# Selective scan: a ring of its own for raw delta, exp over two steps, another order of waits, and sums in halves

### What is the reference?

```python
def step(h, inp):
    u_i, d_i, b_i, c_i = inp
    dA = jnp.exp(d_i[..., None] * A)
    h = h * dA + (d_i * u_i)[..., None] * b_i[:, None, :]
    y = jnp.einsum('gdn,gn->gd', h, c_i)
    return (h, y)
h0 = jnp.zeros((u.shape[0], u.shape[1], A.shape[1]), u.dtype)
_, ys = jax.lax.scan(step, h0, (u_t, d_t, B_t, C_t))
```

### What was edited?

Raw delta gets a ring of its own. SP loads into it as soon as POOL has scaled the slot's former block; POOL now waits until DVE is done with the decay slot, and writes the scaled values there. ACT's exponential takes two steps at once, and DVE waits for it every second step. DVE waits for PE's sum first and ACT's copy last. PE's sum of a chunk over four steps, formerly one piece, becomes two pieces of two directions each, put at other places between the additions.

```diff
--- before.py
+++ after.py
@@ -18,8 +18,8 @@
 BLK=8; RING=4; STEPS=BLK*RING; Y_BLK=16
 DECAY_SCALE=2.0**30; A_LOG_MOST=86.0
 QUAD=4; COLS=32; HRING=16
-Y_STEPS=(5,7,9,11)
-PIECES=((1,0,0,5),(2,1,1,6),(3,2,2,7))
+Y_STEPS=(5,7,9,11); EXP_PART=2
+PIECES=((1,0,0,0,5),(1,2,0,1,5),(2,1,1,0,6),(3,0,1,1,7),(3,2,2,0,7),(0,1,2,1,8))
 
 CHUNK_LO=(0,43,86,DH); NCH=len(CHUNK_LO)-1; CE=43
 
@@ -33,7 +33,7 @@
         def sb(name,shape,dt=F32): return ctx.enter_context(nc.sbuf_tensor("ss_"+name,shape,dt))
         def ps(name): return ctx.enter_context(nc.psum_tensor("ss_"+name,[128,512],F32))
         def sem(name): return ctx.enter_context(nc.semaphore("ss_"+name))
-        decay=sb("decay",[128,RING,BLK*DH])
+        delta=sb("delta",[128,RING,BLK*DH]); decay=sb("decay",[128,RING,BLK*DH])
         drive=sb("drive",[128,RING,BLK*DIRS*DH],BF16)
         bstream=sb("bstream",[TROWS,N_STATE,STEPS],BF16)
         bdiag=sb("bdiag",[128,RING,BLK,N_STATE,GROUPS],BF16)
@@ -89,8 +89,8 @@
                 sp.dma_start(bstream[:,:,:], bterm_d[:,:,bass.ds(i*STEPS,STEPS)]).then_inc(b_in,16)
                 for q in range(RING):
 
-                    wait(sp, decayed[-1], at(i,first,STEPS,(q-RING+1)*BLK))
-                    sp.dma_start(decay[:,q,:], delta_d[:, :, bass.ds((i*STEPS+q*BLK)*DH,BLK*DH)]).then_inc(delta_in[q],16)
+                    wait(sp, scaled, at(i,first,RING,q-RING+1))
+                    sp.dma_start(delta[:,q,:], delta_d[:, :, bass.ds((i*STEPS+q*BLK)*DH,BLK*DH)]).then_inc(delta_in[q],16)
                     if first: sp.wait_ge(drive_zero,q+1)
                     if not first: sp.wait_ge(added[-1], i*STEPS+(q-RING+1)*BLK+2)
                     row=0
@@ -140,9 +140,10 @@
 
             def body(i, first):
                 for q in range(RING):
-                    d=decay[:,q,:].rearrange("p (t d) -> p t d",d=DH)
+                    def steps(x): return x[:,q,:].rearrange("p (t d) -> p t d",d=DH)
+                    wait(pool, decayed[-1], at(i,first,STEPS,(q-RING+1)*BLK))
                     pool.wait_ge(delta_in[q], i*16+16)
-                    pool.tensor_tensor(d,d,neg_a[:,:].unsqueeze(1).broadcast_to((128,BLK,DH)),ALU.mult).then_inc(scaled,1)
+                    pool.tensor_tensor(steps(decay),steps(delta),neg_a[:,:].unsqueeze(1).broadcast_to((128,BLK,DH)),ALU.mult).then_inc(scaled,1)
                     drive_columns(i,first,q)
                     if q%2==1: sum_columns(i,first,q//2)
             body(0,True)
@@ -154,7 +155,7 @@
             act.activation(neg_a[:,:],alog_s[:,:],ACT.Exp).then_inc(a_exp,1)
             def exps(i,q,t):
 
-                d=decay[:,q%RING,t*DH:(t+1)*DH]
+                d=decay[:,q%RING,t*DH:(t+EXP_PART)*DH]
                 if t==0: act.wait_ge(scaled,i*RING+q+1)
                 act.activation(d,d,ACT.Exp,scale=DECAY_SCALE).then_inc(decay_ready,1)
             def copy(i,first,s,c):
@@ -168,8 +169,8 @@
                     for c in range(NCH):
                         if first and s==0: continue
                         copy(i,first,s,c)
-                    if not (first is None and q==RING-1): exps(i,q+1,t)
-            for t in range(BLK): exps(0,0,t)
+                    if t%EXP_PART==EXP_PART-1 and not (first is None and q==RING-1): exps(i,q+1,t-EXP_PART+1)
+            for t in range(0,BLK,EXP_PART): exps(0,0,t)
             body(0,True)
             with act.Fori(1,BODIES-1) as i: body(i,False)
             body(BODIES-1,None)
@@ -196,9 +197,9 @@
                 for s in range(STEPS):
                     q=s//BLK; t=s%BLK
                     for c in range(NCH):
-                        if c==0: dve.wait_ge(decay_ready, i*STEPS+s+1)
+                        if s%EXP_PART==0 and c==0: dve.wait_ge(decay_ready, i*(STEPS//EXP_PART)+s//EXP_PART+1)
+                        dve.wait_ge(added[c], i*STEPS+s+2)
                         wait(dve, copied[c], at(i,first,STEPS,s-1))
-                        dve.wait_ge(added[c], i*STEPS+s+2)
                         a=decay[:,q,t*DH+CHUNK_LO[c]:t*DH+CHUNK_LO[c+1]].unsqueeze(1).broadcast_to((128,DIRS,width(c)))
                         op=dve.tensor_tensor(split(state[c][s%2],c),a,split(state[c][(s-1)%2],c),ALU.mult)
                         op.then_inc(decayed[c],1)
@@ -215,17 +216,19 @@
             for c in range(NCH):
                 for j in range(2):
                     pe.matmul(state[c][j][:,0:HC],zero_w[:,:],zero_x[:,:],start=True,stop=True,skip_group_check=True).then_inc(added[c],1)
-            def sum_chunk(i,first,m,c):
+            def sum_piece(i,first,m,c,half):
 
                 b=m//Y_QUADS; a=m%Y_QUADS
-                wait(pe, copied[c], at(i,first,STEPS,(m+1)*QUAD))
-                if a==0 and c==0:
-                    wait(pe, cd_ready, at(i,first,Y_BODY,b+1))
-                    wait(pe, y_ready, at(i,first,Y_BODY*len(Y_STEPS),(b-1)*len(Y_STEPS)))
+                if half==0:
+                    wait(pe, copied[c], at(i,first,STEPS,(m+1)*QUAD))
+                    if a==0 and c==0:
+                        wait(pe, cd_ready, at(i,first,Y_BODY,b+1))
+                        wait(pe, y_ready, at(i,first,Y_BODY*len(Y_STEPS),(b-1)*len(Y_STEPS)))
+                k=slice(half*DIRS//2,(half+1)*DIRS//2)
                 for r in range(QUAD):
                     at0=a*(DIAG-GROUPS)+r*COLS
-                    op=pe.matmul(of_chunk(ybank[b%2][r*COLS:(r+1)*COLS,:],c),cdiag[:,b%2,at0:at0+COLS],split(hcopy[:,c,(m*QUAD+r)%HRING,:],c),start=(a==0 and c==0),stop=(a==Y_QUADS-1),skip_group_check=True)
-                op.then_inc(summed[c],1)
+                    op=pe.matmul(of_chunk(ybank[b%2][r*COLS:(r+1)*COLS,:],c)[:,k,:],cdiag[:,b%2,at0:at0+COLS],split(hcopy[:,c,(m*QUAD+r)%HRING,:],c)[:,k,:],start=(a==0 and c==0 and half==0),stop=(a==Y_QUADS-1),skip_group_check=True)
+                if half==1: op.then_inc(summed[c],1)
             def body(i,first):
                 for s in range(STEPS):
                     q=s//BLK; t=s%BLK
@@ -238,12 +241,13 @@
                             rows=slice(r*COLS,(r+1)*COLS)
                             op=pe.matmul(split(state[c][s%2][rows,:],c),bdiag[:,q,t].rearrange("p n g -> p (n g)")[:,rows],of_chunk(drive[:,q,t*DIRS*DH:(t+1)*DIRS*DH],c),start=False,stop=True,skip_group_check=True)
                         op.then_inc(added[c],1)
-                        for step,after,chunk,lag in PIECES:
+                        for step,after,chunk,half,lag in PIECES:
                             if (s%QUAD,c)==(step,after) and not (first and s<lag):
-                                sum_chunk(i,first,(s-lag)//QUAD,chunk)
+                                sum_piece(i,first,(s-lag)//QUAD,chunk,half)
             body(0,True)
             with pe.Fori(1,BODIES) as i: body(i,False)
-            for c in range(NCH): sum_chunk(BODIES-1,None,QUADS-1,c)
+            last=[(m,c,half) for m in (QUADS-2,QUADS-1) for _,_,c,half,lag in PIECES if m*QUAD+lag>=STEPS]
+            for m,c,half in last: sum_piece(BODIES-1,None,m,c,half)
         return None
 
 IMG=64; TOK=IMG*IMG; CH=128; INNER=256; RANK=8; TAPS=9
```

### Where does the old version spend its time?

One profiled execution on the slowest core, in us unless ns is written; L12 is line 12 of the kernel. 1 busy time (PEld: TensorE's weight loads), 2 busy tenths in 40 slices (PEclk: granted clock), 3 DMA queues, 4 the chain that ended last, 5 costly groups with the idle time before them and its releaser, 6 DMA issues. The chain is left out here.

```text
span 7766.9 us, 257252 instructions
## 1 busy us (share of the span) xinstructions
PE 6301.9 (81%) x83510; PEld 3167.4 (41%) x83510; DVE 5995.9 (77%) x17280; ACT 4924.6 (63%) x17762; POOL 3413.1 (44%) x2161
## 2 busy tenths in 40 slices
PE   6787867888888888888888888887657898988888
PEld 3443434444444444444444444443543333333444
DVE  6767767888888888988888888887555655656776
ACT  3444534999999999999999999997112333332000
POOL 1311304555555555555555555554543222222555
PEclk7566575999999999999999999998778999999888
DMA  3433526666666666666666666666992000000000
GB/s 82 162 110 117 155 76 195 136 132 133 138 137 136 133 133 132 140 134 135 135 132 132 133 134 134 135 134 141 260 247 75 17 11 14 13 15 20 28 27 26
DMA packets 708072, 869.62 MB, mean 112 GB/s; under 512 B 149648, under 2 KB 583712, under 8 KB 682528
## 3 DMA queue, kind: packets, MB, share of 16 engines
q1 hardware_dynamic: 690464, 850.66, 47.3%
q10 hardware_dynamic: 17408, 16.78, 0.6%
HBM read 615.58 MB, written 251.66 MB: 112 GB/s over the span
## 5 line engine op out<-in xcount | busy, mean ns | idle before, releaser
L203 DVE TENSOR_TENSOR ss_state<-ss_decay,ss_state 128x172 f32<-128x172 f32 (+1 forms) x12288 | 3453.7, 337 | 471.7 <-ACT ss_hcopy L164 176.4
L239 PE MATMUL ss_state<-ss_drive,ss_bdiag 128*32 128x172 bf16 (+1 forms) x49152 | 2903.2, 254 | 647.1 <-DVE ss_state L203 454.4
L164 ACT ACTIVATE ss_hcopy<-ss_state 128x172 f32<-128x172 f32 x12285 | 3291.2, 312 | 96.3 <-DVE ss_state L203 63.4
L239 PEld LDWEIGHTS ss_state<-ss_drive,ss_bdiag 128*32 128x32 bf16 x49152 | 1305.4, 95 | 2357.2 <-DVE ss_state L203 1671.4
L145 POOL TENSOR_TENSOR ss_decay<-ss_decay,ss_neg_a 128x1024 f32<-128x1024 f32 x512 | 1211.3, 2366 | 1787.7 <-DMA ss_decay<-scratch_delta 1787.7
L227 PE MATMUL ss_y<-ss_hcopy,ss_cdiag 128*32 128x172 f32 (+1 forms) x24576 | 1507.5, 323 | 0.0
L159 ACT ACTIVATE ss_decay<-ss_decay 128x128 f32<-128x128 f32 x4096 | 1238.2, 302 | 178.4 <-POOL ss_decay L145 177.3
L132 POOL TENSOR_TENSOR ss_bdiag<-ss_bstream,ss_bmask 48x1024 bf16<-48x1024 bf16 x512 | 967.1, 1889 | 0.0
L378 POOL TENSOR_TENSOR pc_du<-pc_du,pc_dp 128x1024 f32<-128x1024 f32 x128 | 293.1, 2291 | 1028.9 <-ACT pc_dp L432 1028.9
L227 PEld LDWEIGHTS ss_y<-ss_hcopy,ss_cdiag 128*32 128x32 f32 x24576 | 614.2, 112 | 25.5 <-issue 2.7
L877 POOL TENSOR_TENSOR at_ev<-at_v,at_er 128x1024 f32<-128x1024 f32 x128 | 241.5, 1897 | 626.0 <-DVE at_er L933 309.4
(11 more groups left out here) (185 smaller groups left out, 6972.6 us busy)
## 6 DMA issues: line engine op xcount, KB each, us to landing
ss_decay<-scratch_delta SPq DMA_DIRECT2D x512, 512.0 KB, 8.9
scratch_drive<-pc_dp SPq DMA_DIRECT2D x128, 768.0 KB, 3.8
ss_drive<-scratch_drive SPq DMA_DIRECT2D x512, 192.0 KB
ss_drive<-scratch_drive SPq DMA_DIRECT2D x512, 128.0 KB
scratch_y<-ss_ysb SPq DMA_DIRECT2D x1024, 64.0 KB
ss_drive<-scratch_drive SPq DMA_DIRECT2D x512, 64.0 KB
md_ys<-scratch_y SPq DMA_DIRECT2D x128, 256.0 KB, 4.3
md_ys<-scratch_y SPq DMA_DIRECT2D x256, 128.0 KB, 3.9
```

Source lines behind the costliest of these rows:

```text
L164: act.activation(flat(hcopy[:,c,(s-1)%HRING,:],c),flat(state[c][(s-1)%2],c),ACT.Copy).then_inc(copied[c],1)
L203: op=dve.tensor_tensor(split(state[c][s%2],c),a,split(state[c][(s-1)%2],c),ALU.mult)
L239: op=pe.matmul(split(state[c][s%2][rows,:],c),bdiag[:,q,t].rearrange("p n g -> p (n g)")[:,rows],of_chunk(drive[:,q,t*DIRS*DH:(t+1)*DIRS*D ...
```

### How long did it take before?

| | before |
|---|---|
| median of three runs | 7759.19 us |
| profiled execution, its time | 7768.67 us |
| profiled execution, span of the trace | 7766.9 us |
| mean granted TensorE clock, share of full speed | 0.871 |
| PE busy over the span | 6301.9 us (81%) |
| DVE busy | 5995.9 us (77%) |
| ACT busy | 4924.6 us (63%) |
| POOL busy | 3413.1 us (44%) |

### What was predicted before the run?

Between stalls DVE was taken as the limit, 0.927 us a step in the scan. Removing nearly all of 250 us of stalls gives 7510 us, smaller gains of 50 us give 7460 us; range 7310 to 7600.

### Did it help?

The kernel needs nearly the same time, 0.39% more.

The changed kernel takes 7790.88 us (median of 18 runs, 7775.81 to 7811.98) against 7758.48 us for the kernel before (18 runs, 7746.94 to 7780.07): 1.0039 times as long, 95% interval 1.0031 to 1.0047. About 300 us had been forecast to go; 32 us came on top.

A forecast was written before the change was run, and what follows sets the result against it.

The forecast's parts named there:

- The scan's share and the size of the stalls, 250 us: Scan: 4096 steps of 0.988 us, about 4050 us; 0.061 us a step, 250 us in all, put down to stalls.
- The transfer could not start before the decay slot was free: Delta's DMA in the scan: its own ring starts it about a block earlier, hides its landing, returns nearly all of 250 us.
- The smaller gains, 50 us: Scan steps: exponential over two steps, new order of waits and halved sums save 0.012 us a step, 50 us.
- TensorE as the way to end slower: PE's sums in the scan: halves costing as much as wholes give 1.18 us a step, about 8540 us; slower 0.06.

### Why was the prediction wrong?

The main cause of the outcome is that the scan, before and after, is paced by a loop that the change leaves as it was: SyncE, which works through its list in order, starts a body by waiting until GpSimd is done with the single buffer of B terms; GpSimd is done with it only when the fourth block's delta has landed, and that load is one of the last that SyncE issues in the body. The loop measured 31.58 us per body before and 31.77 us after, and all transfers of a body lie in it. With only the load of the B terms moved two blocks down SyncE's list, the changed kernel went from 7790.88 to 7422.74 us and the kernel before from 7758.48 to 7514.20 us; a body then took 28.81 and 29.56 us.

Point by point:

- *The scan's share and the size of the stalls, 250 us.* Right. It had been said that without stalls the kernel before would come to 7510 us, from 0.927 us a step between them; with the stalls removed by the move of that one load it took 7514.20 us, 0.923 us a step. So the size was read rightly from the profile, and only what removes the stalls was not.
- *"The transfer could not start before the decay slot was free", so that a ring of its own would let delta's load start a block earlier and hide its landing.* This step failed. It read a wait for a DMA as a wait for the buffer that the DMA fills. The free slot was not what held the first delta of a body back: SyncE stood in front of it at another wait, 1642 us in all for the buffer of B terms against 57 us for a free slot. With the ring for delta alone the kernel took 7780.16 us, 1.0020 times the kernel before, and ScalarE's wait for the scaled delta stayed at 188 us (177 before). SyncE's list of the kernel before would have told it: no issue at all between the end of one body's loads and the next load of B terms, some 13 us in each body.
- *The smaller gains, 50 us, from the exponential over two steps, the order of waits and the halves.* They were there, larger than forecast, and hidden. Between stalls 16 steps fell from 14.61 to 14.24 us, which over 4096 steps is 95 us; but engines that finish a body sooner only wait longer for the loop, and ScalarE's wait for the scaled delta rose from 177 to 330 us. With the B terms loaded later, these parts and the ring together are worth 91 us (7514.20 to 7422.74). With whole sums put back, 16 steps between stalls took 14.28 us, and with the ring alone 14.60, so the gain is almost all of the exponential and the order of waits; what each of these two gives was not measured.
- *TensorE as the way to end slower: it was to be level with VectorE, at 0.93 us a step, if a half cost 0.3 us.* It did not happen, though the half came out near that price: a piece took 0.32 us in place of 0.46 us. With whole sums put back the changed kernel took 7791.02 us, the same. Where the stalls are gone, TensorE was busy 0.79 us a step with halves and 0.82 in the kernel before with whole sums: in the trace sum pieces and additions overlap, so the lengths of the pieces do not add to the busy time as the forecast added them.
- *The 0.4% on the slow side.* 0.19 us more per pass of the loop, 128 passes, is 24 us, where the medians are 32 us apart and the two profiled executions 20 us. In the changed kernel the fourth delta is issued 1.1 us sooner after the B terms, as SyncE hardly waits for VectorE on the way, and waits 1.3 us longer for its landing and scaling, in which the DMA engines move 1.74 MB where it had been 1.58 MB, at the same rate. The same loss shows without the ring (1.0039) and, at half the size, with the ring alone (1.0020). Why a body's transfers, issued closer together, take 0.2 us longer in all was not isolated and stays open.

The Trainium skill, in "Perfetto Trace Analysis", section "Optimization Strategy", says that the same gap repeating on the engine that should be saturated can mean that there are too few buffers for the next tile. The trace agrees: in the changed kernel VectorE's gaps, up to 4.4 us long, came back body after body, and the buffer was the one of the B terms, not the slots of delta. No run gave the B terms a second buffer.

### What carries over to other kernels?

When an engine waits for a DMA, look first at when that DMA was issued and what its queue's engine did just before: a load at the head of an in-order list that waits for a single buffer holds up every load behind it, however many buffers those have. Put such a load where its buffer comes free anyway, as was done here (a second buffer for it is the other way, not tried), before adding buffers elsewhere. And when once per loop body all engines stand still, follow the releasers round until they close, and measure that loop: here, making engines faster that had next to no part in it lengthened their waits and saved nothing.

### What did the runs show of the hardware?

After a stall TensorE's clock fell, and the restart was slow. Stretches of 4 us of the changed kernel around one stall (length, busy us and instructions of PE, PEld, DVE, ACT and POOL, the granted clock, the DMA engines' share, GB/s):

```profile
3016.00:3020.00 4.00, 3.54 (x112) 2.16 (x112) 3.94 (x17) 3.87 (x17) 0.00 (x0) 1.00 0.94 210
3020.00:3024.00 4.00, 1.34 (x44) 0.68 (x36) 1.08 (x6) 1.34 (x7) 3.23 (x2) 1.00 0.68 136
3024.00:3028.00 4.00, 3.62 (x96) 2.42 (x96) 3.85 (x15) 3.72 (x15) 0.96 (x1) 0.60 1.07 201
3028.00:3032.00 4.00, 3.37 (x108) 2.04 (x108) 3.52 (x14) 3.86 (x15) 3.74 (x2) 0.97 0.99 171
```

PE had 1.34 us of work in the four microseconds of the stall, and in the next four the granted clock was 0.60 of full speed, so mostly the lower level of 1.2 GHz; then it rose to 2.4 GHz again. From 3024.92 us on DVE took 3.61 us for 12 products in a row, 0.30 us each, where 9 in a row at full clock took 2.46 us, 0.27 each. Whether that cost time in the end was not shown: the loop sets the pace, and a quicker restart may only mean a longer wait. Both kernels without the stall show 1.00 from 3000 to 5000 us, those with it 0.93 to 0.95. Away from the stalls, at full clock in both, DVE's pace was the same with them and without: from the start of 30 products without an eviction to the eviction behind them was 8.80 us in the kernel before and in the kernel before with the load moved.
